# A graph-attention kernel's last stage in a new order, with fewer pauses on GpSimd and 14 multiplications whose results nobody reads

### What does this kernel compute?

```python
# layer 0: 8 heads of 64, masked to the neighbours and the node itself
q, k, v = x @ Wqs[h], x @ Wks[h], x @ Wvs[h]
att = softmax(q @ k.T * 64 ** -0.5 + 0.01 * eye - 1e16 * (1 - max(adj, eye)))
x = layernorm(x + sum_h(att @ v @ Wo[h]))
# layer 1, on the new x
h = x @ W_sa
e = where(adj != 0, exp(-leaky_relu(h @ a_left + (h @ a_right).T, 0.01)), 0)
x_a = e / (e.sum(1) + 1e-5) @ h
x_b = adj @ (x @ W_gcnb) + b_gcnb
gate_a = sigmoid([adj @ x, x] @ Wa + ba)
gate_b = sigmoid([adj @ x, x] @ Wb + bb)
x = layernorm(x + sigmoid(gate_a * x_a + gate_b * x_b))
```

### What does the change do?

GpSimd: in unit 22 four waits and two gathers that have no rows there are skipped, so that it comes to `put_rows(7)` sooner; part 1 of the gathers has a pause before every second gather instead of each. VectorE: tiles 7, 8 and 9 are finished before the maximum of units 22 and 24 instead of around the normalisation; behind the last unit `finish(10)` and `finish(11)` come before the first `scale_sums`; the steps of different kinds of own rows stand in another order, so that `scale_sums(5)` comes before `arguments(4)` and `add_residual(2)` between `weights(4)` and `scale_sums(6)`. ScalarE: a square root on a constant (and so its table) ahead of where the first late one is wanted, and another order. TensorE: another order, and `keep_busy`, 14 multiplications of 128x128 by 128x256 into a part of a bank that is read by nobody.

```diff
                             gather_neighbours(u + 3, [1])
+                            if u == NU - 4:
+                                continue
                             pool.wait_ge(s_score, u + 1)
...
-                    for u in range(NU - 3, NU + 2):
-                        for s in range(NT):
-                            if u == finished(s) + 1:
-                                put_rows(s)
-                                for k in range(OWNT - 2):
-                                    if s == OT + HOLD[k] - 1:
-
-                                        pool.wait_ge(s_scan, NT)
-                                        pool.wait_ge(s_scat, 16 * (s + 1))
-                                        for g in range(NG):
-                                            stand_apart()
-                                            gather_sources(pool, k, slice(g, g + 1))
+                    for s in range(OT + HOLD[0] - 1, NT):
+                        put_rows(s)
+                        for k in range(OWNT - 2):
+                            if s == OT + HOLD[k] - 1:
+
+                                pool.wait_ge(s_scan, NT)
+                                pool.wait_ge(s_scat, 16 * (s + 1))
+                                for g in range(NG):
+                                    if k == 0 or g % 2 == 0:
+                                        stand_apart()
+                                    gather_sources(pool, k, slice(g, g + 1))
...
+                    def keep_busy(n):
+
+                        for _ in range(n):
+                            nc.tensor.matmul(BS[:, 2 * P:4 * P], ident[:], wgcn[:, 0, 0:D], start=True, stop=True)
...
                     weigh(NU - 2)
+                    turn_probs(NU - 1)
                     values(NT - 2)
-                    turn_probs(NU - 1)
+                    weigh(NU - 1)
                     project(NT - 2)
-                    weigh(NU - 1)
+                    values(NT - 1)
                     for i in turn_units(0):
                         gather_sums(i)
-                    values(NT - 1)
                     project(NT - 1)
-                    for f in range(2):
-                        for i in turn_units(f):
-                            if f:
-                                gather_sums(i)
-                        for i in turn_units(f):
-                            turn_sums(i)
-                        project_sums(f)
+                    for i in turn_units(0):
+                        turn_sums(i)
+                    project_sums(0)
+                    for i in turn_units(1):
+                        gather_sums(i)
+                    keep_busy(3)
+                    for i in turn_units(1):
+                        turn_sums(i)
                     gather_sums(4)
+                    project_sums(1)
                     turn_sums(4)
                     project_sums(2)
+                    keep_busy(3)
                     gather_sums(5)
+                    keep_busy(2)
+                    turn_sums(5)
+                    keep_busy(4)
                     gather_sums(6)
-                    turn_sums(5)
+                    keep_busy(2)
                     turn_sums(6)
                     project_sums(3)
...
                     weights(0)
+                    turned_probs(NU - 1)
+                    nc.scalar.activation(unused[:, NT - 1:NT], ones[:, 0:1], ACT.Sqrt)
                     values(NT - 2)
-                    turned_probs(NU - 1)
                     weighed(NU - 1)
...
                         if u % 2 == 0:
+                            ending = [s for s in range(NT) if u == finished(s)]
+                            if u >= NU - 4:
+                                for s in ending:
+                                    finish(s)
                             maximum(u)
...
-                    for i in turn_units(0):
-                        scale_sums(i)
                     finish(NT - 3)
                     finish(NT - 2)
+                    scale_sums(0)
                     residual(NT - 1)
                     moments(NT - 1)
+                    scale_sums(1)
                     finish(NT - 1)
+                    arguments(1)
                     gates(0)
-                    arguments(1)
+                    weights(1)
                     mix(0)
-                    weights(1)
-                    add_residual(0)
                     for i in turn_units(1):
                         scale_sums(i)
+                    add_residual(0)
                     arguments(2)
                     weights(2)
+                    scale_sums(4)
                     gates(1)
                     mix(1)
-                    scale_sums(4)
                     add_residual(1)
                     arguments(3)
                     weights(3)
                     gates(2)
+                    mix(2)
+                    scale_sums(5)
                     arguments(4)
                     weights(4)
-                    mix(2)
-                    scale_sums(5)
+                    add_residual(2)
                     scale_sums(6)
-                    add_residual(2)
                     gates(3)
```

More of the change, by code:

```diff
@@ L1062, in _ @@
                     values(NT - 1)
-                    for i in turn_units(0):
-                        turned_sums(i)
+                    turned_sums(0)
                     deviations(len(roots) - 1)
+                    turned_sums(1)
+                    weights(1)
                     sigmoid_gates(0)
-                    weights(1)
                     sigmoid_out(0)
@@ L1076, in _ @@
                     sigmoid_gates(2)
-                    weights(4)
                     sigmoid_out(2)
                     turned_sums(5)
+                    weights(4)
                     turned_sums(6)
@@ L1481, in _ @@
                                 scan_edges(t + 2)
-                            ending = [s for s in range(NT) if u == finished(s)]
-                            for s in ending:
-                                scale_rows(s)
+                            if u < NU - 4:
+                                for s in ending:
+                                    scale_rows(s)
                             normalise(u)
-                            for s in ending:
-                                node_terms(s)
+                            if u < NU - 4:
+                                for s in ending:
+                                    node_terms(s)
                             if t + 2 == OT:
```

### What does the profiler show before the change?

One profiled execution on the slowest core, in us unless ns is written; L12 is line 12 of the kernel. 1 busy time (PEld: TensorE's weight loads), 2 busy tenths in 40 slices (PEclk: granted clock), 3 DMA queues, 4 the chain that ended last, 5 costly groups with the idle time before them and its releaser, 6 DMA issues. The chain is left out here.

```text
span 357.4 us, 7335 instructions; the slowest of 8 cores (353.0 to 357.4 us)
## 1 busy us (share of the span) xinstructions
PE 299.9 (84%) x2632; PEld 257.4 (72%) x2632; DVE 235.6 (66%) x719; ACT 169.3 (47%) x455; POOL 198.6 (56%) x231
## 2 busy tenths in 40 slices
PE   0266698999999999999999999999999999837360
PEld 0255597888888888888988888898889888623130
DVE  6988469379774668778686767857562547555452
ACT  1011035456555754659545665557544775431120
POOL 8039991683975455555555555553525296976400
PEclk9996659999999999999999999999999999985865
DMA  6994896396144523627162352711101011121101
GB/s 188 311 288 116 237 291 179 120 307 229 48 144 149 197 82 76 218 46 231 51 195 84 87 199 45 238 41 54 46 25 30 20 46 59 47 61 48 44 0 54
DMA packets 15641, 44.05 MB, mean 123 GB/s; under 512 B 5492, under 2 KB 8251, under 8 KB 14032
## 3 DMA queue, kind: packets, MB, share of 16 engines
q0 software_dynamic: 8688, 30.40, 28.0%
q1 hardware_dynamic: 6912, 13.13, 12.8%
HBM read 44.58 MB, written 5.58 MB: 140 GB/s over the span
## 5 line engine op out<-in xcount | busy, mean ns | idle before, releaser
L500 POOL DMA_INDIRECT f_xe<-x,f_idx x102 | 104.0, 1019 | 81.0 <-issue 44.8
L665 PE MATMUL f_BS<-f_xeT,f_U 128*128 128x128 f32 x408 | 54.0, 287 | 0.0
L665 PEld LDWEIGHTS f_BS<-f_xeT,f_U 128*128 128x128 f32 x408 | 49.0, 197 | 6.0 <-issue 5.9
L687 PE MATMUL f_BZ<-f_probT,f_xe 128*128 128x128 f32 x408 | 52.1, 281 | 1.1 <-ACT f_crow L1013 1.1
L1166 DVE FIND_INDEX8 f_found<-f_ones,f_adj 128x8 uint32<-128x840 f32 x52 | 52.6, 1027 | 0.0
L1297 DVE TENSOR_REDUCE f_negtop<-f_BS 128x4 f32<-128x512 f32 (+1 forms) x26 | 17.6, 679 | 52.3 <-PE f_BS L665 52.3
L687 PEld LDWEIGHTS f_BZ<-f_probT,f_xe 128*128 128x128 f32 x408 | 47.7, 191 | 4.0 <-ACT f_crow L1013 1.3
L964 ACT ACTIVATE f_prob<-f_BS,f_negtop 128x128 f32<-128x128 f32 x102 | 35.9, 367 | 22.0 <-DVE f_negtop L1297 19.2
L951 ACT ACTIVATE f_U<-f_BT 128x512 f32<-128x512 f32 x52 | 28.6, 606 | 18.0 <-PE f_BT L633 15.8
L647 PE MATMUL f_BX<-f_ident,f_xe 128*128 128x128 f32 x204 | 32.7, 284 | 2.3 <-DMA f_xe<-x,f_idx 2.3
L976 ACT ACTIVATE f_Z<-f_BZ 128x512 f32<-128x512 f32 (+1 forms) x52 | 29.6, 607 | 9.3 <-PE f_BZ L687 5.4
(11 more groups left out here) (224 smaller groups left out, 465.0 us busy)
## 6 DMA issues: line engine op xcount, KB each, us to landing
f_adj<-adj_own SPq DMA_DIRECT2D x2, 1680.0 KB, 18.1
x_table<-f_zeros SPq DMA_DIRECT2D x13, 258.0 KB
f_adj<-adj_own SPq DMA_DIRECT2D x2, 840.0 KB, 7.2
f_xe<-x,f_idx POOLq DMA_INDIRECT x102
f_wq<-Wq SPq DMA_DIRECT2D x1, 512.0 KB, 11.7
f_wkT<-WkT SPq DMA_DIRECT2D x1, 512.0 KB, 12.9
f_wv<-Wv SPq DMA_DIRECT2D x1, 512.0 KB, 6.6
f_wo<-Wo SPq DMA_DIRECT2D x1, 512.0 KB, 9.7
```

Source lines behind the costliest of these rows:

```text
L500: pool.indirect_dma_start(out=xe[:, b, g, :], out_offset=None, in_=dram["x"], in_offset=bass.IndirectOffsetOnAxis(ap=idx_all[:, t, k:k + 1 ...
L665: mm = nc.tensor.matmul(BS[:, g * P:(g + 1) * P], U[t % 2][:, c, k, :], xeT[u % 2][:, c, g, :], start=False, stop=g == n - 1 and c == DC - ...
L687: mm = nc.tensor.matmul(BZ[c][:, g * P:(g + 1) * P], xe[:, u % RING_XE, g, c * P:(c + 1) * P], probT[u % 2][:, g, :], start=True, stop=True)
```

### How long did it take before?

| | before |
|---|---|
| time, median of 3 | 359.7 us |
| profiled execution | 359.06 us, span of its slowest core 357.4 us |
| spans of the 8 cores | 353.0 to 357.4 us |
| PE / DVE / ACT / POOL busy, share of the span | 84% / 66% / 47% / 56% |

### What did the forecast say?

TensorE bounds the kernel up to about 300 us, GpSimd's queue sets its end; last put 4.8 + clock 1.8 + shorter path 0.7 = 7.3 us off 359.7 gives 352.4 us, most likely between 349.2 and 356.0.

### Did it help?

Run time went up by 1.7%.

The changed kernel is slower. Its median is 366.4 us (364.18 to 379.72, four runs) against 359.6 us for the kernel before beside it; the ratio is 1.0171 with a 95% interval of 1.0133 to 1.0209. The forecast was 352.4 us. Medians take in every run, ratios leave out disturbed ones (one die over 1% longer at a lower clock, or the run over 1.5% above the fastest of its kernel), and the profiled executions of two experiments (the one without the added multiplications, and the kernel before with half the pauses) are of disturbed runs, so their traces are read for where a wait stands and for the cores of the other die.

A forecast was written before the change was run, and what follows sets the result against it.

The forecast's parts named there:

- four pauses of part 1 go, 1.7 us: GpSimd's part 1 gathers: four pauses removed, 0.55 us each in the row, about 0.4 net, free its queue 1.7 us sooner.
- The last put gains 4.8 us: GpSimd's put of tile 12: queue free 5.7 us sooner, but gain bounded by tile 12 at 4.3 plus perhaps 0.5.
- Tile 7's put: GpSimd's put of tile 7, which waited 5.16 us for VectorE, should go about 4 us sooner.
- the 0.5 us that tile 12 itself was to gain: TensorE's last tile, at about 315 us, comes a little sooner at best, adding perhaps 0.5 us to the last put's gain.
- The clock kept up is worth 1.8 us: Serial path behind the last arguments: full TensorE clock would save about 3 us; 60% of it counted, 1.8.
- The sum behind the last put: After the put of tile 12: savings of 1.8 us from the clock and 0.7 us from steps taken off the path.
- a shorter order of steps: Behind the last arguments: the mix of kind 2 and the fifth scaling leave the path, saving 0.7 us.
- It could end on the other side by tiles 7 to 9 delaying the scores: Rival at layer 0's end: scores delayed, denser gathers later, tile 12 3 us later, clock low; about 361 us; slower 0.03.

### Why was the prediction wrong?

**The main cause.** The change took four pauses of 0.55 us out of the eight before part 1's gathers (GpSimd's indirect transfers from the table in memory), and on the four cores of one die that held up, by up to 4.5 us at one place, what ScalarE and VectorE see of TensorE's results. With this edit alone in the kernel before, the time rose from 359.9 to 365.5 us (ratio 1.0131, 1.0069 to 1.0194), and on each of the held-up cores the copy of what TensorE had made for tile 12 came 4.3 to 6.6 us late, against 0.04 us on the other die. With these pauses put back into the changed kernel it fell from 366.4 to 361.0 us (ratio 1.0171 to 1.0017), and with a pause before every gather from the table, the last ten included, to 357.7 us (ratio to the kernel before 0.9932, 0.9889 to 0.9975).

**The step that failed: "four pauses of part 1 go, 1.7 us".** The forecast read a pause as time of GpSimd's queue and nothing else, so removing it could only bring the last put (the write of tile 12 to the table) forward. As queue time it was sized right: with this edit alone the put came about 1.8 us sooner on the die that wasn't held up. In the changed kernel even that wasn't needed there: GpSimd waits 2.73 us for tile 12 on core 6. On the other four cores the copy of what TensorE had made for tile 11 started 2.8 to 4.5 us behind its end, with ScalarE idle (0.36 us on every core of the other die). Everything up to the last put hangs on that copy: the put stood 23.4 to 25.1 us behind the last scores on those cores, as in the kernel before (23.4 to 24.1), and the gain was gone. Later, beside ten gathers 1.27 us apart, core 3 was held up again in three places, one of them by 7.4 us (333.27 to 340.66), and needed 43.6 us from the last put to the end where core 6 needed 34.6. That core sets the time. Added up, its idle engines waited 12.4 us beyond the recorded ends of the TensorE work that they needed; its span is 14.8 us over the median of the other die. Part of the rest is the clock: TensorE stood idle for 7.65 us meanwhile, and the next half of a projection took 1.93 us where it took 1.06 on core 6.

**"The last put gains 4.8 us": right in kind where nothing was held up.** On cores 4 to 7 it came 3.9 us sooner after the last scores. Tile 7's put came about 4 us sooner, as was forecast (281.34 to 277.21 us on core 0), and the last put was then bound by tile 12, also as forecast; the 0.5 us that tile 12 itself was to gain came out as 0.4 at most, and the put follows 0.78 us behind tile 12 (311.63 to 312.41 us on core 6), which the forecast had put at nothing.

**"The clock kept up is worth 1.8 us": right in kind, and more.** The granted clock from 330 to 340 us was 1.00 on core 6 against 0.82 on the slowest core before, and the last projection took 1.14 us instead of 2.09. Taking the multiplications out of the kernel with a pause before every gather cost 1.7 us (357.7 to 359.4 us), between two chips, and 2.2 us by the traces' time from the last gather's issue to the end. Taking them out of the changed kernel made the time from the last put to the end 37.5 to 38.7 us on cores 4 to 7 instead of 34.6 to 36.1, 3.2 us on average. The 2.09 us are the time at half clock, 1.2 GHz, the 1.14 us at 2.4 GHz. The Trainium skill, "TensorE: Matmul & The Clock Gate", Part 1, says that the throttled clock is the default and that activity releases it; the trace agrees, since multiplications that nobody reads were enough on all eight cores of the changed kernel (1.14 us), though with a pause before every gather core 0 had 2.09 us in spite of them.

**The sum behind the last put: 2.5 us forecast (1.8 for the clock, 0.7 for a shorter order of steps), about 2 measured** on cores 4 to 7 (34.6 to 36.1 us from the put to the end, 37.1 to 37.2 before). That it comes so near is partly luck. The shorter order did bring the last projection nearer to the last sums: 5.2 us between their starts before, 4.2 to 4.5 us in the changed kernel without the multiplications. But with the last ten gathers close together the last sums themselves came later, 5.2 to 6.5 us behind the issue of the last gather instead of 4.0 to 4.2, so without the multiplications the new order was 1.2 us longer from the last put to the end than the old one. The forecast had no term for that. How it comes about isn't shown; the clock ahead of the last sums is one way: in the changed kernel with part 1's pauses back two cores that were held up nowhere stood at half clock there and needed 38.6 and 38.7 us from the last put to the end. Together with the put cores 4 to 7 of the changed kernel gained about 6 us between the last scores and the end. Their mean span fell by 4.1 us, from 354.5 to 350.4; by subtraction the rest lies ahead of the last scores, which the change hardly touches and where cores of one execution differ by 4 us. Had all eight cores run so, the time would be near 354 us, by an estimate: the kernel with a pause before every gather takes 357.7 us and spends 4 us of it on the ten pauses behind the last put.

**"It could end on the other side by tiles 7 to 9 delaying the scores": the wrong way.** The scores of units 22 to 25 follow each other at the same distances as before (8.85 and 8.36 us in both, then 4.78 against 4.78 to 4.99). The same rival also said that denser gathers would land later, so that tile 12 would come 3 us later, and that the clock would stay low. Tile 12 did come later on cores 0 to 3, 22.6 to 24.3 us behind the last scores instead of 19.1 to 19.3, but not by that way: GpSimd's gathers landed 2.7 us after their issue (median, core 6) as before, and what was late was TensorE's report. The clock did not stay low at the end (1.14 us for the last projection on every core). So the rival had a symptom right, and its reason was another.

**What the other suspects showed.** With the old order of TensorE and ScalarE at the end of layer 0 put back the copy was still 4.7 us late and the time 368.6 us (ratio 1.0092, 1.0028 to 1.0156); without the 14 multiplications it was still 4.5 us late, VectorE was held up again behind the last put, and the time was 369.9 us (ratio 1.0196, 1.0104 to 1.0289). So neither makes the waits. A share of the old order in the time isn't excluded.

**What the page before could have told.** On the cores of the same die small waits of this sort, 0.3 to 1.6 us each, stand all through layer 0 before the change too, 5 to 12 us in sum from 40 to 280 us, and none on the other die, while the last stage has at most 1.0 us of them. These four cores also lacked a quarter to a third of the records of semaphore updates already. A memset of unused values between gathers, in a queue that was late, had no use that the queue's own row showed; its use was on other engines.

**What stays open.** Why one die only, and by which path the gathers reach what TensorE reports, was not tried. Nor is it known why the last ten gathers, as close together before the change, held up nearly nothing there and 1.7 to 4.7 us a core after it, even with the pauses of part 1 back: close gathers alone are not the whole condition. The record doesn't tell whether TensorE's writes or only its updates were late, since its ends are modelled.

A rival that nothing here tests is the recording itself. The cores that are held up are in every trace just those that lack records of updates (3073 to 3559 of some 4780), before the change too. Every run of the experiments has the spans and clocks of its cores on record, so none is known to have run unrecorded. That the pauses change the time as measured is shown; that it would be so without a recording is not.

### What carries over to other kernels?

An instruction without a result may be there for the engines beside it: before its time is booked as a gain, take it out alone, and look on all cores, since the slowest one sets the time. When a consumer starts microseconds after the end of the TensorE work that it waits for and the profile names no releaser, look at what GpSimd's transfers do at that moment, and whether that core lacks records that the others have. The better place for spacing here is part 1, where GpSimd has time to spare (four pauses were worth 5.4 us); behind the last put, where each one delays the end, ten of them cost 4 us and still brought 3.3 us net (361.0 to 357.7 us).

### What did the runs show of the hardware?

Four indirect gathers a little closer, 1.27 us instead of 1.72 us behind the one before, cost a kernel of 360 us 5.6 us (359.9 to 365.5; by the ratio 4.7). The late copy started while part 1's gathers were being issued or just behind them: between 3.2 us before and 1.9 us after the issue of the last one, over the held-up cores of the four kernels with close gathers there; on core 3 of the changed kernel it was 309.22 against 309.59 us. VectorE's and ScalarE's own updates weren't late, only TensorE's: in the last 65 us of core 3 of the changed kernel the recorded updates stand 0.01 us behind the end of the work (median) for the first two and 1.5 us for TensorE, and 0.01 us for all three on core 6.

The Trainium skill, "Perfetto Trace Analysis", section "Tensor Engine Instruction", says that the profiler estimates the end of a matmul from its size, and that PSUM's acknowledgement and the semaphore's update come after it. The trace agrees that the two are different moments: 4.5 us lay between them on core 3 and at most 0.4 us on core 6, for the same instruction of the same kernel.

Which die is held up was not the same on the two chips of the experiments: cores 0 to 3 in all runs on one, cores 4 to 7 on the other. In each case these were the cores whose traces lack a quarter to a third of the update records.
